# Moving each row's inverse deviation into the expert stage, and loading the first chunk of a recurrence by row blocks

## The chip, the cores and the metric

The program runs on one core of a Trainium2 chip. The metric is the device time of one execution in microseconds (us), lower is better; a change is judged by the median over runs.

## The reference: what is computed

A block of three layers on x of 4096 tokens by 256 features, fp32. `_layernorm` has no weights: (x - mean) / sqrt(var + 1e-5).

```python
x = L0_attn_u
x = x + 0.5 * _L0_ffn_ref(_layernorm(x, axis=-1), L0_ffn_Wr, L0_ffn_W1, L0_ffn_b1, L0_ffn_W2, L0_ffn_b2)
x = x + _L0_attn_ref(_layernorm(x, axis=-1), L0_attn_A_real, L0_attn_A_imag, L0_attn_B, L0_attn_C)
x = x + 0.5 * _L0_ffn_ref(_layernorm(x, axis=-1), L0_ffn_Wr, L0_ffn_W1, L0_ffn_b1, L0_ffn_W2, L0_ffn_b2)
```

`_L0_ffn_ref` is a mixture of eight experts: softmax of 8 router scores, the best expert alone, an MLP 256 to 1024 to 256 with gelu, times the highest probability. `_L0_attn_ref` is a linear recurrence over the 4096 tokens with 128 complex diagonal states, read out to 256 features.

## The kernel before

The order of the work is written out by hand, engine by engine, with semaphores; there is no scheduler. It has four stages: entry and routing, the first expert stage, the recurrence, and the second routing and expert stage.

**The first expert stage** (`ffn(1)`) goes over 39 tiles of up to 128 tokens sorted by expert: 32 full ones and 7 of 112 down to 16 rows. For tile q, GpSimd (POOL) has gathered the rows of x and of their records by indirect DMA six tiles ahead (`fetch`, L401). ScalarE (ACT) normalises them (L552), TensorE (PE) turns them (L1195) and makes the two products in split fp16 (L1220; L1242 to L1244), ACT makes the gelu (L587), and VectorE (DVE) splits the operands (L914, L926, L929) and makes the result (L943, L946). In this stage alone DVE then takes the mean and variance of each new row (`bn_stats`, `bn_aggr`, L949 and L950) and stores them behind the row's 256 numbers, columns D and D + 1 of a tile `og` of 258 columns. POOL scatters that tile into the DRAM tensor `x_after_ffn1`, called x1 here (`scatter`, L407). DVE's result for tile q waits for the scatter of tile q - 2, since `og` has two buffers.

**The recurrence** takes x1 back in token order. SP waits for all the scatters (L342) and then issues eight loads of 512 rows, one for each chunk c (L344), into `xs`, four row blocks of 128 tokens side by side. In partition p, block j of chunk c holds token 512 c + 128 j + p. The chunks' norms are prepared in four batches, `BATCHES = ((0, 1), (1, 3), (3, 5), (5, NC))` with NC = 8 chunks: `negative_means(k)` on DVE (L1068) and `inverse_deviations(k)` on POOL (L426 to L430) each wait for the loads of that batch's chunks. POOL adds eps, takes the power -1/2, and makes the bias `nb` and the deviation `sd`. ACT's `normalise(c)` (L604) needs bias and scale; PE's `turn_chunk` (L1276), ACT's `turned` (L613) and PE's `into_states` (L1289) follow, and then DVE's work for a chunk: a product with a rotation (L1076), two scans over the 512 tokens (L1079), a product back (L1088) and a sum (L1091). POOL carries the state from chunk to chunk (L445 to L451). DVE has the first three `negative_means` ahead of its first L1076, and the last one between the scans of chunk 0 and L1088 of chunk 0:

```python
for k in range(len(BATCHES) - 1):
    negative_means(k)
for c in range(NC):
    ...
    scan.then_inc(s_scan, 1)
    if c >= 1:
        logits_of(c - 1)
        add_y(c - 1)
    else:
        negative_means(len(BATCHES) - 1)
```

PE has 48 matmuls without a use (`idle(48, bank[2])`, L1131) between the last product of the expert stage and `turn_chunk(0)`.

## Time and profile before

| what | value |
|---|---|
| runs | 638.29, 638.38, 635.58 us; median 638.29 |
| the profiled execution's own time | 637.01 us |
| its span | 635.2 us |
| PE, DVE, ACT, POOL busy, share of the span | 89%, 74%, 64%, 45% |
| the chain that ended last, by engine | PE 72%, DVE 9%, issue 5%, DMA 4%, SP's queue 4%, ACT 3% |
| loads of x1 (SP) | 8, 516.0 KB each, 8.6 us to landing (median) |

The span is the stretch from the first to the last instruction that the profile shows; the execution's own time is 1.8 us longer. Busy shares are averages over stages with different limits, so the stages have to be read apart. The chain of waits goes back from the last instruction to whatever released it, step by step; what is not on it cost nothing in this execution, and may still come onto it when something else moves.

### The profile page before, as it was taken

The page shows a single profiled execution, that of the slowest core. Times are in us where ns is not written, and L with a number is a line of the kernel's source. Part 1 is how long each engine was busy: PE and PEld are TensorE (multiplying, and loading weights), DVE is VectorE, ACT ScalarE, POOL GpSimd, SP SyncE. Part 2 cuts the span into 40 slices and gives each one's busy share as a digit, 9 for nine tenths or more (in the row PEclk, how much of TensorE's full clock was granted, in tenths as well). Part 3 has the DMA queues.
Part 4 walks back from the last instruction along what each step waited for, and adds up shares of the span by engine and source line. Part 5 has one row for each costly group of instructions (what it writes and reads, how often), then busy time and mean ns, then how long its engine had stood idle before and what let it go on. Part 6 is the DMA issues. An engine that isn't in the chain of part 4 may idle for free.

```text
span 635.2 us, 18687 instructions
## 1 busy us (share of the span) xinstructions
PE 565.5 (89%) x6548; PEld 517.6 (81%) x6548; DVE 469.7 (74%) x1001; ACT 409.6 (64%) x966; POOL 284.7 (45%) x326
## 2 busy tenths in 40 slices
PE   6991169999999999999999997769999999999996
PEld 6890069999999999988966775669999999999985
DVE  5789997788878777777759986346766777776663
ACT  3899977766666666756266641256776667677662
POOL 0033085555545555553372133515555555555542
PEclk9555569999999999999999878769999999999999
DMA  7999022111111111120261232101111111111210
GB/s 253 369 376 344 6 83 59 46 53 52 44 44 53 50 44 50 44 52 17 74 196 68 80 106 79 44 13 50 47 50 45 51 53 50 51 45 50 44 36 1
DMA packets 34873, 51.94 MB, mean 82 GB/s; under 512 B 6747, under 2 KB 27933, under 8 KB 34528
## 3 DMA queue, kind: packets, MB, share of 16 engines
q1 hardware_dynamic: 24800, 31.93, 14.7%
q0 software_dynamic: 9984, 18.83, 10.7%
q8 instruction: 56, 0.92, 0.6%
q14 instruction: 33, 0.27, 0.1%
HBM read 37.98 MB, written 14.59 MB: 83 GB/s over the span
## 4 chain that ended last, share of the span: by engine, by line
PE 72%; DVE 9%; issue 5%; DMA 4%; SPq 4%; ACT 3%; another core or an unknown queue 2%; POOL 0%; ACTq 0%; POOLq 0%; DVEq 0%
PE banks L1220 32%; PE banks L1242 11%; PE banks L1244 11%; PE banks L1243 11%; PE banks L1195 3%; DVE weights_arena L1079 2%; DMA weights_arena<-L_attn_u 2%; PE banks L1153 2%; DMA weights_arena<-x_after_ffn 2%; SPq L307 1%; ACT weights_arena L484 1%; SPq L290 1%; ACT weights_arena L493 1%; DVE weights_arena L1076 1%
## 5 line engine op out<-in xcount | busy, mean ns | idle before, releaser
L587 ACT ACTIVATE weights_arena<-banks,b1t,inv 128x128 f32<-128x128 f32 (+7 forms) x624 | 220.8, 458 | 35.3 <-PE banks L1220 31.7
L1220 PE MATMUL banks<-weights_arena 128*128 128x128 f16 (+7 forms) x3744 | 217.6, 216 | 9.3 <-issue 7.5
L1220 PEld LDWEIGHTS banks<-weights_arena 128*128 x3744 | 204.4, 99 | 16.8 <-issue 14.7
L1242 PE MATMUL banks<-weights_arena 128*128 (+7 forms) x624 | 170.3, 273 | 0.2 <-issue 0.2
L1244 PE MATMUL banks<-weights_arena 128*128 (+7 forms) x624 | 170.1, 273 | 0.0
L1243 PE MATMUL banks<-weights_arena 128*128 (+7 forms) x624 | 170.1, 273 | 0.0
L926 DVE TENSOR_SCALAR weights_arena<-weights_arena,hscale 128x512 f16<-128x512 f32 (+4 forms) x156 | 75.2, 482 | 53.8 <-ACT weights_arena L587 49.8
L929 DVE SCALAR_TENSOR_TENSOR weights_arena<-weights_arena,hscale 128x512 f16<-128x512 f32 (+4 forms) x156 | 110.0, 705 | 5.6
L568 ACT ACTIVATE weights_arena<-banks,xscale 128x256 f16<-128x256 f32 (+7 forms) x78 | 35.6, 456 | 112.0 <-PE banks L1195 93.5
L401 POOL DMA_INDIRECT recf<-records,sorti x78 | 76.3, 979 | 23.8 <-issue 23.8
L407 POOL DMA_INDIRECT out<-weights_arena,sorti x39 | 39.5, 1013 | 92.9 <-DVE weights_arena L946 87.0
L407 POOL DMA_INDIRECT x_after_ffn<-weights_arena,sorti x39 | 39.5, 1013 | 84.8 <-DVE weights_arena L950 77.9
L914 DVE SCALAR_TENSOR_TENSOR weights_arena<-banks,xscale,weights_arena 128x256 f16<-128x256 f32 (+7 forms) x78 | 35.9, 460 | 47.1 <-issue 29.5
L1242 PEld LDWEIGHTS banks<-weights_arena 128*128 128x128 f16 (+7 forms) x624 | 62.4, 100 | 6.5 <-issue 0.5
L1244 PEld LDWEIGHTS banks<-weights_arena 128*128 128x128 f16 (+7 forms) x624 | 62.4, 100 | 6.4
L1243 PEld LDWEIGHTS banks<-weights_arena 128*128 128x128 f16 (+7 forms) x624 | 62.4, 100 | 5.6
L401 POOL DMA_INDIRECT weights_arena<-L_attn_u,sorti x39 | 46.6, 1196 | 28.9 <-DVE sorti L895 17.4
L552 ACT ACTIVATE weights_arena<-weights_arena,recf 128x256 f32<-128x256 f32 (+7 forms) x78 | 46.0, 590 | 6.2 <-DMA recf<-records,sorti 5.8
L943 DVE SCALAR_TENSOR_TENSOR weights_arena<-banks,inv,weights_arena 128x256 f32<-128x256 f32 (+7 forms) x78 | 37.4, 480 | 15.9 <-PE banks L1244 12.3
L401 POOL DMA_INDIRECT weights_arena<-x_after_ssm,sorti x39 | 39.1, 1002 | 17.0 <-issue 11.6
L946 DVE SCALAR_TENSOR_TENSOR weights_arena<-weights_arena,recf 128x256 f32<-128x256 f32 (+7 forms) x78 | 37.8, 484 | 2.8
L697 DVE SCALAR_TENSOR_TENSOR weights_arena<-weights_arena,wscale 128x2048 f16<-128x2048 f32 x16 | 37.0, 2341 | 3.3 <-ACT weights_arena L493 3.3
(216 smaller groups left out, 644.0 us busy)
## 6 DMA issues: line engine op xcount, KB each, us to landing
weights_arena<-L_ffn_W SPq DMA_DIRECT2D x16, 1024.0 KB, 12.6
weights_arena<-x_after_ffn SPq DMA_DIRECT2D x8, 516.0 KB, 8.6
weights_arena<-L_attn_u SPq DMA_DIRECT2D x8, 512.0 KB, 10.9
x_after_ssm<-weights_arena SPq DMA_DIRECT2D x8, 512.0 KB, 2.9
weights_arena<-L_ffn_b SPq DMA_DIRECT2D x2, 1024.0 KB, 5.5
recf<-records,sorti POOLq DMA_INDIRECT x78
weights_arena<-L_attn_u,sorti POOLq DMA_INDIRECT x39
x_after_ffn<-weights_arena,sorti POOLq DMA_INDIRECT x39
```

What stands on the lines that cost most here:

```text
L401: pool.indirect_dma_start(to, None, source, bass.IndirectOffsetOnAxis(ap=sorti[:, q, index:index + 1].bitcast(U32), axis=0)).then_inc(s["g ...
L407: pool.indirect_dma_start(dst, bass.IndirectOffsetOnAxis(ap=sorti[:, q, 2:3].bitcast(U32), axis=0), og[q % 2] if ph == 1 else og[q % 2][:, ...
L552: act.activation(xng[q % 2][0:w], xg[q % RING][0:w], ACT.Identity, bias=recf[0:w, q % RING, 0:1], scale=recf[0:w, q % RING, 1:2]).then_inc ...
L587: last = act.activation(hb[q % 2][:, f, 0:width(q)], src, ACT.Gelu, bias=b1t[:, bass.ds(e * FC + f, 1)], scale=inv1[:, bass.ds(e, 1)])
L926: dve.tensor_scalar(hs[q % 2][:, 0, f, of], hb[q % 2][:, f, of], sc, None, ALU.mult) \
L929: dve.scalar_tensor_tensor(hs[q % 2][:, 1, f, of], hb[q % 2][:, f, of], sc, hs[q % 2][:, 0, f, of], ALU.mult, ALU.subtract).then_inc(s["hs ...
L943: dve.scalar_tensor_tensor(o, acc, i2, b2b[0:w, bass.ds(e * D, D)], ALU.mult, ALU.add) \
L946: last = dve.scalar_tensor_tensor(o, o, recf[0:w, q % RING, 2:3], xg[q % RING][0:w], ALU.mult, ALU.add)
L1220: last = pe.matmul(acc[:, f * P:f * P + n_cols], weights[wpart * DC + d], xts[q % 2][:, xpart, d, 0:n_cols], start=(n == 0), stop=(n == 5))
L1242: pe.matmul(acc, hs[q % 2][:, 0, f, of], high, start=(f == 0), stop=False)
L1243: pe.matmul(acc, hs[q % 2][:, 0, f, of], low, start=False, stop=False)
L1244: last = pe.matmul(acc, hs[q % 2][:, 1, f, of], high, start=False, stop=(f == FC - 1))
```

## The change

In the first expert stage POOL now adds eps to the variance in column D + 1 of the tile and raises it to -1/2, in place, ahead of each scatter, so that x1 holds mean and inverse deviation. POOL's `inverse_deviations` is gone. DVE makes the bias as -mean times that column (L1068 becomes a product of two columns) and the deviation as its reciprocal; both count in `s_nb`. ACT takes its scale from `xs` itself. SP loads the first chunk in four DMAs of 128 rows, and for chunk 0 DVE and ACT go block by block. A separate semaphore after the routing's subtraction is replaced by a wait right behind it, which happens twice, once in each routing.

```diff
-            for c in range(NC):
+            for i in range(CT):
+                sp.dma_start(xs[:, i, :], x1_chunks[0][:, i, :]).then_inc(s_block[i], 16)
+            for c in range(1, NC):
                 sp.dma_start(xs[:, c * CT:(c + 1) * CT, :], x1_chunks[c]).then_inc(s_load[c], 16)
...
                 def scatter(q):
 
                     pool.wait_ge(s["o"], q + 1)
+                    if ph == 1:
+                        deviation = og[q % 2][0:width(q), D + 1:D + 2]
+                        chain.link(pool.tensor_scalar(deviation, deviation, EPS, None, ALU.add))
+                        chain.link(pool.tensor_tensor(deviation, deviation, mhalf[0:width(q), 0:1], ALU.pow))
                     pool.indirect_dma_start(dst, bass.IndirectOffsetOnAxis(ap=sorti[:, q, 2:3].bitcast(U32), axis=0),
...
-            def inverse_deviations(k):
-
-                first, last = BATCHES[k]
-                for c in range(first, last):
-                    pool.wait_ge(s_load[c], 16)
-                of = slice(first * CT, last * CT)
-                chain.link(pool.tensor_scalar(var1[:, of], xs[:, of, D + 1], EPS, None, ALU.add))
-                chain.link(pool.tensor_tensor(rs[:, of], var1[:, of], mhalf[:, of], ALU.pow))
-                pool.wait_ge(s_neg, k + 1)
-                pool.tensor_tensor(nb[:, of], nb[:, of], rs[:, of], ALU.mult).then_inc(s_nb, 1)
-                pool.tensor_tensor(sd[:, of], rs[:, of], var1[:, of], ALU.mult).then_inc(s_nb, 1)
...
             def normalise(c):
 
-                act.wait_ge(s_nb, 1 + 2 * sum(first <= c for first, last in BATCHES[1:]))
+                if c >= 1:
+                    act.wait_ge(s_nb, norms_known(c) - 1)
...
+                    if c == 0:
+                        act.wait_ge(s_nb, i + 1)
                     act.activation(uns[c % 2][:, i, :], xs[:, j, 0:D], ACT.Identity, bias=nb[:, j:j + 1],
-                                   scale=rs[:, j:j + 1]).then_inc(s_un, 1)
+                                   scale=xs[:, j, D + 1:D + 2]).then_inc(s_un, 1)
...
             def negative_means(k):
 
                 begin, end = BATCHES[k]
-                for c in range(begin, end):
+                if k == 0:
+                    for i in range(CT):
+                        dve.wait_ge(s_block[i], 16)
+                        dve.scalar_tensor_tensor(nb[:, i:i + 1], xs[:, i, D:D + 1], -1.0, xs[:, i, D + 1:D + 2], ALU.mult,
+                                                 ALU.mult).then_inc(s_nb, 1)
+                for c in range(max(begin, 1), end):
                     dve.wait_ge(s_load[c], 16)
                 of = slice(begin * CT, end * CT)
-                dve.tensor_scalar(nb[:, of], xs[:, of, D], -1.0, None, ALU.mult).then_inc(s_neg, 1)
+                if k:
+                    dve.scalar_tensor_tensor(nb[:, of], xs[:, of, D], -1.0, xs[:, of, D + 1], ALU.mult, ALU.mult).then_inc(s_nb, 1)
+                dve.reciprocal(sd[:, of], xs[:, of, D + 1]).then_inc(s_nb, 1)
```

**POOL, from the last scatter of the expert stage into the recurrence.** Lines are those of each kernel; `o_1` is DVE's finished tile, `s_load` a landed load, `pool_chain` POOL's own last instruction, `weights_arena` the memory in which `xs` and `og` lie. Before:

```order
L407 DMA x_after_ffn<-weights_arena,sorti 4096x258 [waits o_1] x6
L426 TENSOR_SCALAR var<-weights_arena 128x4 [waits s_load0]
L427 TENSOR_TENSOR rs<-var,mhalf 128x4 [waits pool_chain]
L429 TENSOR_TENSOR nb<-nb,rs 128x4 [waits s_neg,pool_chain]
L430 TENSOR_TENSOR sd<-rs,var 128x4
L426 TENSOR_SCALAR var<-weights_arena 128x8 [waits s_load2,s_load1]
```

Now:

```order
L415 TENSOR_SCALAR weights_arena<-weights_arena 32x1 [waits o_1]
L416 TENSOR_TENSOR weights_arena<-weights_arena,mhalf 32x1 [waits pool_chain]
L417 DMA x_after_ffn<-weights_arena,sorti 4096x258 [waits pool_chain]
L415 TENSOR_SCALAR weights_arena<-weights_arena 16x1 [waits o_1]
L416 TENSOR_TENSOR weights_arena<-weights_arena,mhalf 16x1 [waits pool_chain]
L417 DMA x_after_ffn<-weights_arena,sorti 4096x258 [waits pool_chain]
L441 TENSOR_TENSOR ev<-weights_arena,turn 128x1 [waits s_scan]
```

Two instructions, each waited for, now stand between a finished tile and its scatter, and nothing on POOL waits for a load of x1 any more.

**DVE, from the first load to the second chunk's product.** Before:

```order
L1068 TENSOR_SCALAR nb<-weights_arena 128x4 [waits s_load0,dve_chain]
L1068 TENSOR_SCALAR nb<-weights_arena 128x8 [waits s_load2,s_load1]
L1068 TENSOR_SCALAR nb<-weights_arena 128x8 [waits s_load4,s_load3]
L1076 TENSOR_TENSOR weights_arena<-turn,banks 128x1024 [waits s_g]
L1079 SCALAR_TENSOR_TENSOR weights_arena<-rho,state,weights_arena 128x512 [waits s_mod]
...
L1068 TENSOR_SCALAR nb<-weights_arena 128x12 [waits s_load7,s_load6,s_load5]
L1088 TENSOR_TENSOR weights_arena<-weights_arena,back 128x1024 [waits s_scan]
```

Now:

```order
L1064 SCALAR_TENSOR_TENSOR nb<-weights_arena 128x1 [waits s_load0,dve_chain]
L1064 SCALAR_TENSOR_TENSOR nb<-weights_arena 128x1 [waits s_block1]
...
L1071 RECIPROCAL sd<-weights_arena 128x4
L1070 SCALAR_TENSOR_TENSOR nb<-weights_arena 128x8 [waits s_load2,s_load1]
L1071 RECIPROCAL sd<-weights_arena 128x8
L1070 SCALAR_TENSOR_TENSOR nb<-weights_arena 128x8 [waits s_load4,s_load3]
...
L1079 TENSOR_TENSOR weights_arena<-turn,banks 128x1024 [waits s_g]
...
L1070 SCALAR_TENSOR_TENSOR nb<-weights_arena 128x12 [waits s_load7,s_load6,s_load5]
L1071 RECIPROCAL sd<-weights_arena 128x12
L1091 TENSOR_TENSOR weights_arena<-weights_arena,back 128x1024 [waits s_scan]
```

Each batch has one instruction more, the first batch waits block by block, and the waits for loads 4 and 7 stand where they stood: ahead of the first chunk's product, and ahead of its product back.

## Rows read from the trace of the kernel before

**Rows 1.** Windows, first expert stage: length, busy PE, PEld, DVE, ACT, POOL; clock, DMA, GB/s.

```profile
95.00:295.00 200.00, 196.20 (x2631) 182.59 (x2629) 158.90 (x344) 136.36 (x361) 105.85 (x104) 1.00 0.17 49
```

**Rows 2.** Timeline of POOL in that stage; columns as in Rows 7, idle before in brackets.

```profile
206.37 1.01 POOL L407 DMA_INDIRECT x_after_ffn<-weights_arena,sorti  x1 [1.55 <-DVE weights_arena L950]
207.69 1.14 POOL L401 DMA_INDIRECT weights_arena<-L_attn_u,sorti  x1 [0.30 <-issue]
209.14 0.95 POOL L401 DMA_INDIRECT recf<-records,sorti  x1 [0.30 <-issue]
212.42 1.01 POOL L407 DMA_INDIRECT x_after_ffn<-weights_arena,sorti  x1 [2.33 <-DVE weights_arena L950]
...
217.60 1.01 POOL L407 DMA_INDIRECT x_after_ffn<-weights_arena,sorti  x1 [1.55 <-DVE weights_arena L950]
```

**Rows 3.** Chain of waits around the change of stage: start us, us, what.

```profile
309.68 0.18 DVE weights_arena L950
...
309.91 0.71 issue
310.62 2.13 DMA x_after_ffn<-weights_arena,sorti
...
312.87 0.38 SPq L344
...
318.79 9.63 DMA weights_arena<-x_after_ffn
...
328.55 0.18 DVE nb L1068
```

**Rows 4.** Timeline of the vector engine, start of the recurrence.

```profile
324.18 0.17 DVE L1068 TENSOR_SCALAR nb<-weights_arena 128x8 f32<-128x8 f32 x1 [4.01 <-DMA weights_arena<-x_after_ffn]
324.26 1.22 DVE L1076 TENSOR_TENSOR weights_arena<-turn,banks 128x1024 f32<-128x1024 f32 x1
325.51 2.46 DVE L1079 TENSOR_TENSOR_SCAN weights_arena<-rho,state,weights_arena 128x512 f32<-128x512 f32 x2
...
328.63 1.22 DVE L1088 TENSOR_TENSOR weights_arena<-weights_arena,back 128x1024 f32<-128x1024 f32 x1
...
335.63 1.22 DVE L1088 TENSOR_TENSOR weights_arena<-weights_arena,back 128x1024 f32<-128x1024 f32 x1
```

**Rows 5.** Windows over the loading of x1: the last two numbers are DMA share, GB/s.

```profile
314.00:316.00 2.00, 2.00 (x20) 2.00 (x19) 1.93 (x3) 0.00 (x0) 0.00 (x0) 1.00 0.98 285
...
318.00:320.00 2.00, 1.91 (x17) 1.70 (x15) 0.00 (x1) 1.61 (x4) 0.43 (x3) 1.00 1.08 362
...
326.00:328.00 2.00, 1.86 (x5) 0.85 (x6) 1.97 (x2) 2.00 (x5) 1.89 (x3) 1.00 0.24 79
```

**Rows 6.** Timeline of all engines: PE's filler and ScalarE's first normalisation.

```profile
307.97 10.98 PE L1131 MATMUL banks<-iota_r,ident 128*128 128x128 f32 x96
...
318.39 2.07 ACT L604 ACTIVATE weights_arena<-weights_arena,nb,rs 128x256 f32<-128x256 f32 x4 [12.06 <-POOL nb L429]
```

**Rows 7.** Timeline of POOL there: start us, us, engine, line, operation, out<-in.

```profile
316.69 0.25 POOL L426 TENSOR_SCALAR var<-weights_arena 128x4 f32<-128x4 f32 x1 [5.08 <-DMA weights_arena<-x_after_ffn]
317.03 1.05 POOL L427 TENSOR_TENSOR rs<-var,mhalf 128x4 f32<-128x4 f32 x1
318.15 0.21 POOL L429 TENSOR_TENSOR nb<-nb,rs 128x4 f32<-128x4 f32 x1
...
326.75 1.22 POOL L430 TENSOR_TENSOR sd<-rs,var 128x8 f32<-128x8 f32 x1
```

**Rows 8.** Line 366 alone: the one power of a single column.

```profile
L366 POOL TENSOR_TENSOR ev<-ev,mhalf x1: 583/583/583, 14.8 to 14.8; 128x1 f32<-128x1 f32 x1
```

**Rows 9.** Lines of the vector engine: reciprocals, busy us, mean ns.

```profile
L690 DVE RECIPROCAL wscale<-bound 128x2 f32<-128x2 f32 x8 | 1.3, 166 | 0.3
```

**Rows 10.** Timeline of SP's queue: issues of 128 KB, then the next.

```profile
2.18 0.43 SPq L295 DMA_DIRECT2D weights_arena<-L_attn_B  x1
2.66 0.43 SPq L296 DMA_DIRECT2D weights_arena<-L_attn_C  x1
```

20 lines of the change are left out of this document (8 added, 12 removed).

## Prediction

> **What bounds the kernel now.** I read the windows by stage first, then the chain of waits where one stage passes into the next, then the timelines of the engines there.
>
> In the first expert stage the tensor engine is busy for 196.20 of 200 us, the vector engine for 158.90 and POOL for 105.85 [rows 1]. So POOL has room there on average. Its room inside a tile is smaller than that looks: three scatters lie 11.23 us apart, two tiles of 5.62 us. In one tile POOL goes through a scatter and two gathers in 3.72 us (206.37 to 209.14 + 0.95), and then sits idle for 2.33 or 1.55 us, 1.94 in the mean [rows 2]. Of that idle time some 0.71 us is no waiting for the tile. It lies between the tile's end and the DMA instruction, and the chain calls it issue [rows 3]. POOL's true slack is about 1.2 us a tile.
>
> At the end of this stage the chain leaves the tensor engine. It goes through the last tile's statistics, that tile's scatter (landed 2.13 us after its start), SP's loads of x1 (the first issued at 312.87), and the landing of the last load at 318.79 + 9.63 = 328.42 [rows 3]. From 314 on the DMA share is about 1 and the rate reaches 362 GB/s; after 326 it falls to 0.24 [rows 5]. The loads are bound by the transfer of 8 x 516 KB, and the whole of x1 has to make the round trip.
>
> The vector engine is tied to these loads twice. Its first product (324.26) comes right behind the batch that waits for chunk 4 (324.18). Its product back for chunk 0 (328.63) comes behind the batch that waits for chunk 7 (328.55), while the scans had ended at 327.97 [rows 3, 4]. From there the engine runs chunk after chunk with a period of 7.00 us (328.63 to 335.63) [rows 4]. What the change of stage is worth is therefore read at one point: the start of the first product back. Whatever is late there is late at the end.
>
> **The change part by part.**
>
> *Eps and power ahead of each scatter.* The add takes 0.34 us from start to start (316.69 to 317.03), the power of one column 0.58 [rows 8], and the step to the next instruction 0.07 (317.03 + 1.05 to 318.15) [rows 7]: 0.99 us for a tile, 39 times. For 38 tiles I cost it at nothing. POOL's slack of 1.2 us covers it, barely, leaving 0.2. The rows of a tile must have landed two tiles later, 11.2 us away, and a scatter would take 0.99 + 0.71 + 2.13 = 3.83 us of that. The gathers run six tiles ahead. If that cover is gone, it is the first rival. For the last tile the 0.99 us lies on the chain, ahead of the scatter that SP waits for. Less is possible: between two DMA instructions without a wait the pause is 0.31 us (207.38 to 207.69) [rows 2], so 0.40 of the 0.71 may be waking up, which POOL would then do ahead of the add. That gives 0.59. More is possible too: a POOL instruction of 0.21 us took 1.22 beside the vector engine's scans [rows 4, 7]. Held like that, the two cost 2.0 more, 2.99 in all. I take **+0.99**, since the vector engine runs short instructions just then.
>
> The hold itself: the POOL instruction that started at 326.75 ended at 327.97, the moment at which the scans ended [rows 4, 7]. The Trainium skill, SBUF — State Buffer, "Who interferes with whom", has it that a vector instruction with two SBUF inputs and a GpSimd instruction that reads SBUF take turns for whole instructions. By that rule every add and power could wait, or make the vector engine wait; the trace agrees in this one place, and the first rival carries it.
>
> A second rule speaks against the change, and here a row speaks against the rule. The power at 317.03, the first after more than a hundred DMA instructions, took 1.05 us for four columns, against 0.58 for one [rows 7, 8]: nothing was loaded ahead of it. The Trainium skill, GPSIMD Engine Reference, "Instruction dispatch", gives approximately 6 us for the first call to a freshly loaded kernel. If each switch from DMA to power paid that, 39 x 6 = 234 us, as an estimate from that page, would come on top of the sum. By the row its chance is 0.01, which lies within the slower part below.
>
> *Chunk 0 in four loads.* SP has three issues more. An issue of 128 KB takes 0.48 us from start to start (2.18 to 2.66) [rows 10]. A block of 132 KB at 362 GB/s takes 0.365. So while the four are issued, the engines get less than they can move: 4 x (0.48 - 0.365) = **+0.46** for every later chunk. The bounds are 0, if what follows fills the gap, and 3 x 0.48 = 1.44, if all the issue time shows.
>
> *POOL's norms removed.* For chunk 0 they lay between 316.69 and ACT's start at 318.39 [rows 6, 7], 1.70 us, and blocks let ACT start earlier still. I cost this at **0**. The tensor engine's filler runs until 307.97 + 10.98 = 318.95 whatever comes [rows 6], and the vector engine's first product waits for chunk 4, its product back for chunk 7. The cover is the load itself. If it were gone, the filler would be late next, and the gain would be some tenths.
>
> *Vector engine.* A reciprocal in each batch, 0.17 us [rows 9]; the one of the last batch is on the path: **+0.17** (0.1 to 0.3). The product that replaces the change of sign costs the same. The wait behind the routing's subtraction I cost at nothing: next on that engine in the second routing is a wait for the tensor engine's counts, and in the first one the weights still occupy ACT.
>
> **Sum.** 0.99 + 0.46 + 0.17 = +1.62 us, between 0.7 and 4.7 by the ends. Against the profiled execution's own 637.01 (span 635.2) this is 638.6. That execution lies 1.28 below the median, 638.29, of runs between 635.58 and 638.38, so the sum on the median would be 639.9. I put the forecast between the two: **639.2**. One measurement of this kernel tells about 0.5%, 3.2 us, from no change.
>
> **The rivals.** *POOL becomes the bound of the expert stage* (clearly slower). New work of 0.99 in a slack of 1.2 leaves 0.2 us a tile. If add and power meet the vector engine's long instructions and wait, on average, more than that, POOL falls back tile by tile. It can do so by some 5 us in all before a scatter or a gather is missed, that is by 0.15 on each of 33 tiles. So it decides from about 0.35 us of extra waiting a tile. At 0.65 us it would cost 33 x 0.45 - 5, some +10: 649. For it: the hold of 1.0 us [rows 7] and 158.90 of 200 us of vector work [rows 1]. Against it: a tile's add comes right when the vector engine has ended that tile and has to wait anyway, and POOL catches up where the small tiles have no gathers left.
>
> *The earlier start of chunk 0 is carried through.* If the vector engine's waits for chunks 4 and 7 were not the ones that decide, the path would run over ACT and the tensor engine. It would gain what the filler allows: nothing before 318.95, and of the 2.07 us in which ACT paces four blocks about a third of a microsecond. That is -0.4 in all: 636.6. Against it: the landing at 328.42, with the scans over at 327.97 [rows 3, 4].
>
> **Chances.** The forecast's case 0.80, POOL as the bound 0.12, the earlier start 0.08. The range leaves out POOL's 649 and reaches from the lowest run with the low sum (635.58 + 0.7 = 636.3, which takes in the second rival) to the highest run with the high sum (638.38 + 4.7, about 643). Of the first case I give 0.04 to more than 3.2 us, so slower is 0.12 + 0.04 less a little for a mild bound, 0.15; faster 0.03, for a shift of the runs alone; the rest, 0.82, is no difference.
>
> **What would show it.** Right: add and power 39 times at about 0.25 and 0.58 us; the last scatter starting about 1 us later behind its tile; the last load landing about 1.4 us later, near 329.9; the first product back near 330.2, with the same 7.00 us to the next; ACT's first normalisation more than a microsecond earlier, and the first transpose still right behind the filler. Wrong: a first product back earlier than 328.63; POOL without idle time before its scatters in the middle of the expert stage, with vector or tensor engine waiting for a scatter or a gather; a tile period above 5.62 us.

## Result and the profile after

The changed kernel is slower. It takes 646.82 us (median of 10 runs, 641.94 to 654.62) against 637.22 us for the kernel before (10 runs, 634.57 to 638.38) in the same comparison. The medians lie 9.6 us apart. The ratio is 1.0143, interval 1.0116 to 1.017; it goes by the fast runs alone, so without the one at 654.62. The profiled execution of the changed kernel took 643.11 us (span 641.3), one of its shorter ones. The median of the kernel before lies between 636.57 and 637.70 us in four of the six comparisons of this study and at 645.14 and 647.12 us in the other two. The chip is not shown to be the reason, as one comparison of each kind has the same chip number. So every ratio below is against the kernel before in the same comparison.

The two traces, stretch by stretch (the end of a tile is the end of its `bn_aggr`; the first tile of all ends at 103.4 to 106.0 us in every profile of this study, of the kernel before or of any other, so that difference of 2.0 us can't be put down to the change):

| stretch | before, us | after, us | difference |
|---|---|---|---|
| start to the end of the first tile | 103.5 | 105.5 | +2.0 |
| end of tile 0 to end of tile 31 (full tiles) | 175.6 | 178.2 | +2.6 |
| tiles 32 to 38 (the small ones) | 30.8 | 31.5 | +0.7 |
| end of tile 38 to SP's first load | 3.0 | 4.7 | +1.7 |
| first load to the first product back | 15.8 | 16.1 | +0.3 |
| to the first gelu of the second expert stage | 90.1 | 88.1 | -2.0 |
| second expert stage and the end | 216.5 | 217.2 | +0.7 |

The -2.0 in the sixth row is none of the change's either: in the profiles of this study that stretch takes between 86.4 and 92.1 us, with the norms made as before or as now.

Timeline of POOL in the middle of the first expert stage, changed kernel (start us, us, line, operation; idle time before and its end in brackets); it answers to [rows 2]:

```profile
205.52 1.18 POOL L417 DMA_INDIRECT x_after_ffn<-weights_arena,sorti  x1 [0.83 <-POOL weights_arena L416]
207.01 1.01 POOL L407 DMA_INDIRECT weights_arena<-L_attn_u,sorti  x1 [0.31 <-issue]
208.32 1.17 POOL L407 DMA_INDIRECT recf<-records,sorti  x1 [0.30 <-issue]
209.51 0.25 POOL L415 TENSOR_SCALAR weights_arena<-weights_arena 128x1 f32<-128x1 f32 x1
209.84 0.57 POOL L416 TENSOR_TENSOR weights_arena<-weights_arena,mhalf 128x1 f32<-128x1 f32 x1
211.24 1.11 POOL L417 DMA_INDIRECT x_after_ffn<-weights_arena,sorti  x1 [0.83 <-POOL weights_arena L416]
```

POOL waits for no other engine here. Where [rows 2] show 1.55 and 2.33 us of idle time before a scatter, the add now follows the gather at once, and the only pauses of any length are 0.83 us between the power and the scatter and 0.3 between the DMA instructions. Two scatters lie 5.72 us apart (205.52 to 211.24).

POOL's groups in the changed kernel from 100 to 316 us (line, operation, count, busy us, mean ns, idle before), and its waits (us, times, longest):

```profile
L417 POOL DMA_INDIRECT x_after_ffn<-weights_arena,sorti x38 | 45.5, 1197 | 34.0 <-POOL weights_arena L416 29.8 <-issue 4.3
L416 POOL TENSOR_TENSOR weights_arena<-weights_arena,mhalf 128x1 f32<-128x1 f32 (+7 forms) x39 | 24.4, 625 | 3.2
L415 POOL TENSOR_SCALAR weights_arena<-weights_arena 128x1 f32<-128x1 f32 (+7 forms) x39 | 10.4, 265 | 9.3 <-DVE weights_arena L946 8.6
```

```profile
POOL x_after_ffn L417 <- POOL weights_arena L416: 29.8, 36, 0.8
...
POOL weights_arena L415 <- DVE weights_arena L946: 8.6, 5, 4.3
```

POOL waits for a finished tile 5 times in 39. In the kernel before it was 37 times:

```profile
POOL x_after_ffn L407 <- DVE weights_arena L950: 77.9, 37, 4.2
```

The windows of the first expert stage answer to [rows 1] (one of them, and the sum over 95 to 295 us: PE 194.32 where it was 196.20, POOL 142.49 where it was 105.85):

```profile
200.00:250.00 50.00, 49.63 (x654) 45.28 (x652) 37.92 (x78) 32.51 (x86) 36.26 (x43) 1.00 0.16 48
...
sum 200.00, PE 194.32 PEld 176.49 DVE 153.76 ACT 133.22 POOL 142.49; mean PE 38.86 PEld 35.30 DVE 30.75 ACT 26.64 POOL 28.50
```

The chain of waits at the end of that stage, changed kernel (start us, us, what); it answers to [rows 3]:

```profile
305.23 3.08 issue
308.31 2.63 DMA x_after_ffn<-weights_arena,sorti
...
311.17 0.48 DVE weights_arena L939
...
314.56 1.09 POOL x_after_ffn L417
315.69 0.23 POOL weights_arena L415
315.93 0.07 issue
316.00 0.73 POOL weights_arena L416
316.78 0.73 issue
317.51 2.31 DMA x_after_ffn<-weights_arena,sorti
319.93 0.33 SPq L348
...
326.83 8.79 DMA weights_arena<-x_after_ffn
335.75 0.21 DVE nb L1070
335.96 0.14 DVE sd L1071
336.10 1.09 DVE weights_arena L1091
```

POOL and its scatters are now on the chain for the last tiles: the result at 311.17 waited for a scatter, and the last tile (ended at 315.21) starts its own add only at 315.69, behind the scatter of the tile before. Its scatter starts 2.30 us after the tile's end, where it was 0.77 [rows 3]. From the first load on, the stretch is nearly what it was (+0.3 us).

### The profile page after: what moved, and what is told of

Read it like the earlier page. It is cut to its first block, busy times and chain, and to the rows that moved or that the text cites. A ratio compares the mean times of both kernels' runs of the same rounds, so it can differ in the third digit from the quotient of the medians.

```text
span 641.3 us, 18752 instructions
## 1 busy us (share of the span) xinstructions
PE 567.5 (88%) x6548; PEld 515.1 (80%) x6548; DVE 468.4 (73%) x1008; ACT 410.7 (64%) x966; POOL 317.8 (50%) x388
## 4 chain that ended last, share of the span: by engine, by line
PE 74%; DVE 10%; issue 7%; ACT 3%; DMA 3%; SPq 1%; POOL 1%; DVEq 0%; POOLq 0%; ACTq 0%
PE banks L1223 31%; PE banks L1245 10%; PE banks L1247 10%; PE banks L1246 10%; PE banks L1156 4%; PE banks L1198 3%; PE banks L1128 2%; DVE weights_arena L1082 2%; ACT weights_arena L478 1%; DMA weights_arena<-x_after_ffn 1%; ACT weights_arena L487 1%; PE banks L1323 1%; DVE weights_arena L1056 1%; DVE weights_arena L1091 1%; DVE weights_arena L1079 1%
## 5 line engine op out<-in xcount | busy, mean ns | idle before, releaser
L581 ACT ACTIVATE weights_arena<-banks,b1t,inv 128x128 f32<-128x128 f32 (+7 forms) x624 | 223.3, 455 | 69.5 <-PE banks L1223 55.1
L1223 PE MATMUL banks<-weights_arena 128*128 128x128 f16 (+7 forms) x3744 | 212.9, 215 | 9.9 <-issue 8.5
L407 POOL DMA_INDIRECT recf<-records,sorti x78 | 79.6, 1020 | 23.8 <-issue 23.8
L417 POOL DMA_INDIRECT x_after_ffn<-weights_arena,sorti x39 | 46.7, 1196 | 34.8 <-POOL weights_arena L416 30.6
L407 POOL DMA_INDIRECT weights_arena<-L_attn_u,sorti x39 | 45.0, 1155 | 29.0 <-DVE sorti L891 17.4
L407 POOL DMA_INDIRECT weights_arena<-x_after_ssm,sorti x39 | 39.2, 1005 | 17.0 <-issue 11.6
```

Of the source, the lines that this page charges most:

```text
L407: pool.indirect_dma_start(to, None, source, bass.IndirectOffsetOnAxis(ap=sorti[:, q, index:index + 1].bitcast(U32), axis=0)).then_inc(s["g ...
L417: pool.indirect_dma_start(dst, bass.IndirectOffsetOnAxis(ap=sorti[:, q, 2:3].bitcast(U32), axis=0), og[q % 2] if ph == 1 else og[q % 2][:, ...
L581: last = act.activation(hb[q % 2][:, f, 0:width(q)], src, ACT.Gelu, bias=b1t[:, bass.ds(e * FC + f, 1)], scale=inv1[:, bass.ds(e, 1)])
L1223: last = pe.matmul(acc[:, f * P:f * P + n_cols], weights[wpart * DC + d], xts[q % 2][:, xpart, d, 0:n_cols], start=(n == 0), stop=(n == 5))
```

## The experiments

Two measures from the profiles go with each run. *Pauses* are the tensor engine's: over the 31 tiles that follow the first one, each step between the starts of two successive matmuls that is longer than 0.17 us, less 0.11 (the ordinary step of the second product; 0.056 in the first), added up. *Two tiles* is the mean length of two tiles between the ends of tiles 8 and 30. The stage is the time from the end of tile 0 to that of tile 31. These measures come from one profiled execution a run; the ratio comes from all the runs of a comparison. The only profile of the kernel before is from a comparison in which it took 637 us.

| run | against before | stage, us | pauses, us | stage less pauses | two tiles, us |
|---|---|---|---|---|---|
| before | | 175.6 | 4.5 | 171.1 | 11.34 |
| after | 1.0143 (1.0116 to 1.017) | 178.2 | 9.1 | 169.1 | 11.56 |
| blocks alone | 1.0016 (0.9975 to 1.0058) | 177.7 | 8.2 | 169.6 | 11.55 |
| power alone | 1.0125 (1.0063 to 1.0188) | 186.1 | 15.5 | 170.6 | 12.11 |
| no add | 1.0152 (1.0081 to 1.0222) | 183.9 | 11.8 | 172.1 | 11.89 |
| gathers between | 1.0209 (1.014 to 1.0278) | 183.3 | 12.7 | 170.6 | 11.88 |
| power aside | 1.0018 (0.9992 to 1.0044) | 176.3 | 6.5 | 169.8 | 11.41 |
| late scatter | 1.003 (0.9999 to 1.0061) | 178.2 | 8.0 | 170.2 | 11.53 |
| twelve tiles | 1.0068 (1.0036 to 1.0101) | 179.5 | 8.5 | 171.0 | 11.76 |
| fills | 1.0143 (1.0101 to 1.0186) | 183.5 | 10.1 | 173.4 | 11.87 |
| next tile | 1.0308 (1.026 to 1.0356) | 181.9 | 12.4 | 169.5 | 11.76 |
| wait for x | 1.0082 (1.005 to 1.0113) | 178.2 | 9.4 | 168.9 | 11.61 |
| wait for half | 1.0037 (1.0005 to 1.0068) | 178.1 | 9.3 | 168.8 | 11.65 |
| wait for both | 1.0108 (1.0055 to 1.0162) | 179.2 | 7.3 | 171.8 | 11.67 |
| third gather | 1.1581 (1.1507 to 1.1655) | 259.0 | 79.2 | 179.8 | 16.18 |
| SP load | 1.0107 (1.0062 to 1.0152) | 182.7 | 11.3 | 171.4 | 11.82 |
| split block | 0.9842 (0.9796 to 0.9889) | 170.3 | 0.0 | 170.3 | 11.03 |
| power and wait | 1.0184 (1.0124 to 1.0244) | 179.8 | 9.2 | 170.7 | 11.64 |
| power, split | 1.0097 (1.0059 to 1.0136) | 177.5 | 9.3 | 168.2 | 11.46 |
| blocks, split | 0.9926 (0.9893 to 0.9958) | 170.6 | 0.0 | 170.6 | 11.01 |

One column moves less than the others: the stage less the tensor engine's pauses is 168 to 173 us in every run but the one with a third gather, while the stage itself goes from 170 to 186. So most of what a kernel loses or wins in this stage, it loses or wins in pauses of the tensor engine. In the kernel before, the changed kernel and the run with fills, 84 of the 89 steps counted are 0.2 to 0.6 us long; in the kernel before all 22 lie in the second half of the first product, where the program has no wait. The profile calls most of them issue.

Not all of a ratio is this stage's, though. In the two comparisons where the kernel before takes 645 and 647 us, the second expert stage and the end take 219 to 228 us in every profile, against 215 to 219 in the others, and no run changes that code. The gathers between and the power and wait have the longest of them, 228.2 and 228.4 us, so part of their loss may lie there.

### Which part of the change

**Blocks alone.** The kernel before, with chunk 0 in four loads:

```diff
-            for c in range(NC):
+            for i in range(CT):
+                sp.dma_start(xs[:, i, :], x1_chunks[0][:, i, :]).then_inc(s_load[0], 16)
+            for c in range(1, NC):
...
```

> The kernel before, with chunk 0 loaded in four row blocks and nothing else changed. Both theories put the loss in the first expert stage, so both expect no difference from the kernel before: -0.5 to +1.0 us, the first product back some 0.3 us later behind the first load's issue. If the loss sat in the loads, +3 us or more.

**Power alone.** The changed kernel, with chunk 0 in one load:

```diff
-            for i in range(CT):
-                sp.dma_start(xs[:, i, :], x1_chunks[0][:, i, :]).then_inc(s_block[i], 16)
-            for c in range(1, NC):
+            for c in range(NC):
...
-                        dve.wait_ge(s_block[i], 16)
+                        dve.wait_ge(s_load[0], 16)
```

> The changed kernel with chunk 0 in one load again: add and power ahead of each scatter remain. Both theories expect the whole loss, +8 to +10 us on the kernel before. If blocks were part of it, clearly less.

The blocks alone cannot be told from the kernel before; the power alone carries the loss, +1.25%. In its profile the stage of the full tiles takes 186.1 us where that of the blocks alone takes 177.7 in the same comparison.

### Is POOL too full?

**No add.** The changed kernel without the add of eps, 0.33 us a tile less for POOL:

```diff
-                        chain.link(pool.tensor_scalar(deviation, deviation, EPS, None, ALU.add))
```

> The changed kernel without the add: eps is left out of the first inverse deviations. Saturation (POOL has no time left in a tile: 5.43 us at the least against 5.55): the least falls to 5.10, and the loss to +2 to +4 us. Hold (each POOL instruction beside the vector engine's long ones costs the stage time): one of two is gone, the loss falls by a third at most, to +6 to +8.

**Gathers between.** The changed kernel with the two gathers put between power and scatter, so that the pause behind the power costs POOL nothing:

```diff
                 for q in range(NT):
+                    if ph == 1:
+                        deviations(q)
+                        if q + RING < NT:
+                            fetch(q + RING)
                     scatter(q)
-                    if q + RING < NT:
+                    if ph == 2 and q + RING < NT:
                         fetch(q + RING)
...
```

> The changed kernel with the two gathers put between the power and the scatter, so that the scatter's wait for the power is over before its turn. Saturation: POOL's least time for a tile falls by about 0.5 to 4.9 us, and the loss to +2 to +3 us. Hold: the same instructions at nearly the same places, the loss stays at +8 to +10.

Neither helped (+1.5% and +2.1%), although POOL had room again in the full tiles: with the gathers between, it waited for a finished tile 19 times, 28.0 us in all, and without the add 29 times, 23.6 us. The power alone has room too: 17 times, 16.4 us. A POOL without slack is therefore not the whole cause, and this theory, my first one, fell.

### Work, reads or lateness?

**Power aside.** The kernel before, with an add and a power of one column in every tile that nothing waits for:

```diff
                     if q + RING < NT:
                         fetch(q + RING)
+                    if ph == 1:
+                        aside = var1[0:width(q), 0:1]
+                        chain.link(pool.tensor_scalar(aside, mhalf[0:width(q), 0:1], 1.0, None, ALU.add))
+                        chain.link(pool.tensor_tensor(aside, aside, mhalf[0:width(q), 0:1], ALU.pow))
```

> The kernel before, with an add and a power of one column on POOL in every tile of the first expert stage, on a spare column, behind the tile's gathers; the scatter is as before and waits for neither. POOL's own work for a tile is that of the changed kernel, and so is what it reads. If the two instructions disturb the other engines by their being there (a hold), or if POOL's time for a tile decides, the stage stays long: +1.2% to +2% against before, two tiles in 11.8 to 12.2 us. If what counts is that the scatter starts later behind its tile, this kernel is like before: within 0.4%, two tiles in 11.2 to 11.5 us.

**Late scatter.** The kernel before, gathers ahead of the scatter:

```diff
+                    if ph == 1 and q + RING < NT:
+                        fetch(q + RING)
                     scatter(q)
-                    if q + RING < NT:
+                    if ph == 2 and q + RING < NT:
                         fetch(q + RING)
```

> The kernel before, without add and power, with the gathers of the tile six ahead put in front of the scatter, so that each scatter starts about 2.7 us later behind its tile. If a later scatter is what lengthens the stage: +1% to +2%. If it is the add and the power (a hold, or POOL's time): within 0.4% of before. If any shift between the engines can put them into another repeating pattern: the periods of the tiles show one that differs from 11.2 us for two tiles from the first tiles on, and the sign is open.

**Twelve tiles.** The changed kernel with add and power in tiles 12 to 23 alone:

```diff
-                    if ph == 1:
+                    if ph == 1 and 12 <= q < 24:
                         deviation = og[q % 2][0:width(q), D + 1:D + 2]
```

> The changed kernel with add and power in tiles 12 to 23 of the first expert stage alone; in the other 27 tiles the column keeps the variance, so part of the norm is left out. If the two instructions cost what they cost tile by tile (a hold, POOL's time, a later scatter): two tiles take 11.2 to 11.5 us up to tile 11, 11.8 to 12.2 in tiles 12 to 23, and 11.2 to 11.5 again behind them; in all +0.3% to +0.6% against before. If they only push the engines into another pattern that then keeps itself up: the period stays long behind tile 24, and in all it is +0.7% or more.

**Fills.** The changed kernel with four fills of an unread tile in place of add and power:

```diff
-                        chain.link(pool.tensor_scalar(deviation, deviation, EPS, None, ALU.add))
-                        chain.link(pool.tensor_tensor(deviation, deviation, mhalf[0:width(q), 0:1], ALU.pow))
+                        for _ in range(4):
+                            chain.link(pool.memset(unread[:], 0.0))
...
```

> The changed kernel with four fills of a 32-column tile that nobody reads in place of add and power, linked as these are and ahead of the scatter; the inverse deviation is left out. POOL reads nothing from SBUF there, and the scatter is later by some 1.5 us as in the changed kernel. If POOL's reads beside the vector engine's are the cause: within 0.4% of before. If the scatter's delay, or POOL's time, is the cause: +1% to +2%, as with the power.

These four, from one comparison, are the core of the study. POOL's work, with its reads, costs next to nothing when it stands behind the gathers (+0.2%, an interval that takes in no change). A scatter that starts late costs little (+0.3%, just not clear of no change). But instructions that read nothing, put ahead of POOL's block of DMA instructions (the scatter and the two gathers), cost as much as the change (+1.4%). POOL was not full in that run: it waited for a finished tile 29 times in the full tiles, 23.9 us. So it is neither what the add and the power do nor the lateness of the scatter alone; what is left of these four is that the whole block starts later behind the finished tile. How much later is not what I expected: in the mean over tiles 3 to 30 the scatter starts 0.82 us behind the tile's end in the kernel before, 1.55 with fills and 2.40 in the changed kernel. The twelve tiles show that it is paid tile by tile: from tile 12 to tile 23 the ends lie 6.02 us apart in the mean (between 5.89 and 6.17), where it is 5.64 from tile 0 to tile 12 and 5.59 from tile 25 to tile 31, and the loss is +0.7%, some 4 us or 0.36 a tile.

The Trainium skill, SBUF — State Buffer, "Who interferes with whom", which the prediction drew on, has a vector instruction with two SBUF inputs contend with a GpSimd instruction that reads SBUF, and not with one that only writes it. By that rule the power aside would have been slow and the fills fast; the runs show the reverse, so this is not the mechanism here.

Timeline of the run with fills, tensor engine, ScalarE and POOL, one after the other (the first rows are the first product of a tile, 48 matmuls in two halves of 24):

```profile
183.41 2.56 PE L1223 MATMUL banks<-weights_arena 128*128 128x128 f16 x43
186.19 0.44 PE L1223 MATMUL banks<-weights_arena 128*128 128x128 f16 x5 [0.22 <-issue]
...
184.08 0.59 ACT L546 ACTIVATE weights_arena<-weights_arena,recf 128x256 f32<-128x256 f32 x1
186.44 2.92 ACT L581 ACTIVATE weights_arena<-banks,b1t,inv 128x128 f32<-128x128 f32 x8 [1.76 <-PE banks L1223]
...
183.23 1.04 POOL L408 DMA_INDIRECT weights_arena<-L_attn_u,sorti  x1 [0.30 <-issue]
184.57 0.95 POOL L408 DMA_INDIRECT recf<-records,sorti  x1 [0.30 <-issue]
186.32 0.68 POOL L416 MEMSET unread<- 128x32 f32 x4 [0.80 <-DVE weights_arena L946]
```

Two things happen to the tensor engine while POOL is at its gathers (183.23 to 185.52) and just behind them. It stops inside a product, after 43 of 48 matmuls, and goes on at 186.19, 0.67 us behind the end of the second gather. And its signal comes late: the 24th matmul starts at about 183.41 + 23 x 0.056 = 184.70 and is over at some 184.9, yet ScalarE, idle since 184.67, is let into the gelu of that half only at 186.44. The trace's signal times say the same: 186.29 for a modelled end of 184.91. From the end of tile 0 to that of tile 31 of the kernel before I set each signal of the tensor engine beside the modelled end of its matmul. Of 33 signals whose matmul ended outside the stretch from POOL's second DMA instruction of a block to 0.6 us behind its last one, none was more than 0.3 us late; of 91 inside it, 63 were, by up to 1.77 us. In the run with fills it was none of 37 outside. In the changed kernel it was 6 of 71, all six while POOL was at the scatter or between it and the first gather. The pauses are tied to POOL in the same way. In the kernel before every one of the 22 ends 0.41 to 0.76 us behind the end of a second gather, a stretch of a third of a microsecond a tile; with fills 30 of 34 end 0.3 to 0.8 us behind one. (One of the 22: the matmuls stop at 193.97 and go on at 194.41, and the gather had ended at 193.72.) In the changed kernel it is 14 of 33; most of its pauses, 20, lie in the second product, and 8 between the transposes and the first product, where the program has waits. The Trainium skill, Perfetto Trace Analysis, "Summary: the profiler window per engine type", has it that the tensor engine's end is estimated and not observed, so a late signal may also be a late matmul; the trace agrees with its model where POOL is not at a DMA, with signals 0.01 us behind the modelled end in the median.

### The place of POOL's block

**Next tile.** The changed kernel; when tile q is done, POOL scatters tile q - 1, gathers, and then makes add and power of tile q:

```diff
-                    scatter(q)
+                    if ph == 2:
+                        scatter(q)
+                    elif q >= 1:
+                        pool.wait_ge(s["o"], q + 1)
+                        scatter(q - 1)
                     if q + RING < NT:
                         fetch(q + RING)
+                    if ph == 1:
+                        deviations(q)
+                if ph == 1:
+                    scatter(NT - 1)
...
```

> The changed kernel with the same add and power on the same column, but with another order on POOL: when tile q is finished, POOL first issues the scatter of tile q - 1 (whose power was made a tile earlier) and the two gathers, and then makes add and power for tile q. POOL has the same work, the scatter of a tile starts a whole tile later, and the block of three DMA instructions starts as early behind a finished tile as in the kernel before. If the change loses because that block of three is shifted against the tensor engine's tile (its signals are held back while POOL is at the second and third DMA instruction): two tiles in 11.2 to 11.5 us, and within 0.5% of before. If POOL's work, its reads or a late scatter are the cause: +1.2% or more, as the changed kernel.

**Wait for x, wait for half, wait for both.** The kernel before, no work added, POOL's block waiting for a later event of the vector engine (in the second and third for `hsplit` of `q * 2 + 5` and `q * 2 + 6`):

```diff
                 for q in range(NT):
+                    if ph == 1 and q + 3 < NT:
+                        pool.wait_ge(s["xt"], q + 4)
                     scatter(q)
```

> The kernel before with nothing added but one wait: in the first expert stage POOL's block (scatter, two gathers) waits for the vector engine's next instruction too, the split of x, so the block starts some 1.3 us later behind a finished tile. No add, no power, no other POOL work. If the shift of the block is the cause: 11.7 to 12.1 us for two tiles, +1.0% to +1.6%, the half-0 signal of the first product 1 to 2 us late in every tile. If POOL's work or its reads are the cause: within 0.4% of before.

> As the run with the wait for the split of x, but waiting for the split of the first half of h: the block starts some 3 us later than in the kernel before. By the held signals: the held stretch then begins behind the half-0 signal and takes the half-1 signal of the first product; the stage lies between, 11.2 to 11.9 us for two tiles, 0% to +1.2%. If only lateness counts: worse than the wait for the split of x, +1.5% or more.

> As above, waiting for the split of the second half of h: the block starts some 4.3 us later than in the kernel before. By the held signals: the held stretch lies on the second product and the transposes, the two signals of the first product are free; within 0.5% of before, 11.0 to 11.5 us for two tiles, a gain of up to 0.5% if the signals decide and the gathers still land in time; a loss if they don't, with ScalarE's normalisation waiting for a gather. If only lateness counts: worst of the three, +2% or more.

The wait for x is a delay without any work, and it costs: +0.8%, less than the 1.0% to 1.6% I expected, with two tiles in 11.61 us. Its scatter starts 2.04 us behind the finished tile, 1.22 later than before, so the fills with 0.73 lose more by a smaller delay. Later still is not steadily worse: +0.4% with the wait for the half, at 3.32 us. The loss does not grow in step with the delay; that the place counts is shown, a rule for which place costs how much is not. With the wait for both, +1.1%, a new wait shows, ScalarE's for the gathers (here, us in total, times, longest):

```profile
ACT weights_arena L554 <- DMA recf<-records,sorti: 25.0, 20, 3.6
```

The next tile was my attempt to keep the power and restore the block's place, and it failed in all (+3.1%). Where nothing else waits, its pairs of tiles mostly took 11.3 to 11.6 us, about what the kernel before takes; but a scatter that starts a whole tile later is waited for, as `og` has two buffers (vector engine, 107 to 290 us):

```profile
DVE weights_arena L950 <- DMA x_after_ffn<-weights_arena,sorti: 7.9, 6, 2.7
```

The seven small tiles, which come faster (30.8 us in the kernel before), take 41.5 us here.

### POOL's DMA instructions or the transfers?

**Third gather.** The kernel before with one more gather on POOL in every tile, 2 KB of records into a spare tile:

```diff
                         fetch(q + RING)
+                    if ph == 1:
+                        if q:
+                            pool.wait_ge(aside, 16 * q)
+                        pool.indirect_dma_start(var1[:, 0:4], None, rec_dram[1], bass.IndirectOffsetOnAxis(
+                            ap=sorti[:, q, 1:2].bitcast(U32), axis=0)).then_inc(aside, 16)
...
```

> The kernel before with one DMA instruction more on POOL in every tile of the first expert stage: behind the two gathers it gathers the 128 records of the tile that is just done (16 bytes a row) once more, into a spare tile that nobody reads there. (A semaphore is freed for it as the change does.) If POOL's DMA instructions themselves hold the tensor engine's signals: the held stretch is about 1.3 us longer and takes the signals of the first product too; two tiles in 11.7 to 12.2 us, +1% to +2%. If the transfers count: 2 KB more a tile, within 0.4%.

**SP load.** The same bytes by a load of SP:

```diff
+            for q in range(NT):
+                sp.wait_ge(S[1]["o"], q + 1)
+                if q:
+                    sp.wait_ge(aside, 16 * q)
+                sp.dma_start(var1[:, 0:4], rec_dram[1][P * (q % NJ):P * (q % NJ + 1)]).then_inc(aside, 16)
             for k in range(RING):
                 sp.wait_ge(S[1]["scat"][k], 16 * in_slot(k))
...
```

> The kernel before with the same 2 KB more in every tile, but fetched by SP with a plain load behind each finished tile; POOL has nothing more to do. If POOL's DMA instructions hold the signals: within 0.4% of before, two tiles in 11.2 to 11.5 us. If any further transfer of many small rows beside the tensor engine costs: like the third gather, +1% to +2%.

**Split block.** The kernel before, with a wait between the scatter and the gathers:

```diff
                     scatter(q)
+                    if ph == 1 and q + 2 < NT:
+                        pool.wait_ge(s["hsplit"], q * 2 + 5)
                     if q + RING < NT:
                         fetch(q + RING)
```

> The kernel before with POOL's block cut in two: the scatter right behind the finished tile, the two gathers only when the vector engine has split the first half of h, some 3 us later. POOL has no new work. If the place of the DMA instructions in the tensor engine's tile decides, the time changes though nothing is added: which signals are then held is the second product's behind the scatter, little, and the half-1 signal behind the gathers; I expect 0% to +1%, with some waits of ScalarE for a gather. If only POOL's work or a late scatter counts: within 0.3% of before.

**Power and wait.** The changed kernel with that wait behind the power, ahead of the whole block:

```diff
                         chain.link(pool.tensor_tensor(deviation, deviation, mhalf[0:width(q), 0:1], ALU.pow))
+                        if q + 2 < NT:
+                            pool.wait_ge(s["hsplit"], q * 2 + 5)
```

> The changed kernel with one wait more and nothing less: behind add and power POOL waits for the vector engine's split of the first half of h before it issues the scatter and the gathers. Everything on POOL starts later than in the changed kernel. If the place of the block decides: faster than the changed kernel, as the run that waited for this split without a power, +0.3% to +0.9% against before. If lateness or POOL's work decides: +1.4% or more.

A fourth DMA instruction in a row costs 15.8%, about 100 us. By the profiles the full tiles of this stage are 83 us longer (259.0 us against 175.6) and the small ones 9; the tensor engine's pauses are 79.2 us where they were 4.5. POOL meanwhile waits 94.0 us, 18 times, for a finished tile. The size was beyond anything I expected. The same bytes through SP cost +1.1%, against my "within 0.4%". So an extra transfer is not free, but as a DMA instruction of POOL it costs some fifteen times as much.

The split block is the surprise on the good side: -1.6%, and no pause in its profile. Power and wait was a miss (+1.8% where I expected less than the changed kernel). Its profile says why that run does not test the place of the block: POOL came to the wait late and seldom waited there (4 times, 4.6 us in all), and ScalarE waited for gathers (14.1 us, 17 times).

### The change with the better place

**Power, split** and **blocks, split.** The changed kernel, and the blocks alone, each with the wait of the split block between scatter and gathers:

```diff
                     scatter(q)
+                    if ph == 1 and q + 2 < NT:
+                        pool.wait_ge(s["hsplit"], q * 2 + 5)
```

> The changed kernel with POOL's block cut as in the split block: add, power and scatter behind the finished tile, the two gathers when the vector engine has split the first half of h. If the gathers' place was what the change lost: -0.5% to -1.5% against before. If the power costs by itself, in the tile or at the end of the stage: within 0.5% of before, and 0.5% to 1.5% behind the run without it.

> The split block again, with chunk 0 in four loads as in the change, and the norms in the recurrence as before: everything of the run beside it but the power. -0.7% to -1.7% against before, two tiles in 10.9 to 11.2 us.

Blocks and split run in 632.46 us (8 runs) against 637.46 for the kernel before, -0.7%, and so beat it in a second comparison. The split block without the four loads took about as long (635.47 us), but there the kernel before took 645.14, hence its -1.6%. With the power the gain is gone, +1.0%. The timelines of POOL show the reason; first power and split, then blocks and split:

```profile
219.07 1.16 POOL L407 DMA_INDIRECT recf<-records,sorti  x1 [0.30 <-issue]
220.25 0.25 POOL L415 TENSOR_SCALAR weights_arena<-weights_arena 128x1 f32<-128x1 f32 x1
220.59 0.57 POOL L416 TENSOR_TENSOR weights_arena<-weights_arena,mhalf 128x1 f32<-128x1 f32 x1
221.98 1.31 POOL L417 DMA_INDIRECT x_after_ffn<-weights_arena,sorti  x1 [0.83 <-POOL weights_arena L416]
223.60 1.00 POOL L407 DMA_INDIRECT weights_arena<-L_attn_u,sorti  x1 [0.31 <-DVE weights_arena L927]
```

```profile
220.18 1.01 POOL L409 DMA_INDIRECT x_after_ffn<-weights_arena,sorti  x1 [1.11 <-issue]
221.87 0.98 POOL L403 DMA_INDIRECT weights_arena<-L_attn_u,sorti  x1 [0.68 <-DVE weights_arena L933]
223.15 0.94 POOL L403 DMA_INDIRECT recf<-records,sorti  x1 [0.30 <-issue]
```

With the power POOL has no time left in a tile: the add follows the gather, the three DMA instructions mostly stand in a row again with 0.31 us between them, and the wait for the half binds in 9 of the 31 tiles. Without it the wait binds in every tile. The rows show one of its short pauses, 0.68 us between scatter and gather; about every other tile has 1.3 to 1.9, and the gathers start 2.16 us after the scatter in the mean instead of 1.32 [rows 2]. I had thought of 3 us; less is enough. The groups of the tensor engine's first product, 107 to 274 us, in the kernel before, in the run with fills and with blocks and split (busy us, mean ns, idle before):

```profile
L1220 PE MATMUL banks<-weights_arena 128*128 128x128 f16 (+1 forms) x1420 | 87.4, 219 | 1.7 <-issue 0.7
```

```profile
L1223 PE MATMUL banks<-weights_arena 128*128 128x128 f16 x1355 | 84.8, 219 | 5.1 <-issue 4.7
```

```profile
L1224 PE MATMUL banks<-weights_arena 128*128 128x128 f16 (+2 forms) x1463 | 85.8, 219 | 0.0
```

A matmul takes the same 219 ns in all three; the pauses are what came and went.

## Why the prediction was wrong

The forecast, 639.2 us and no difference, was wrong, and its range ended at 643.0. Step by step:

- **The step that failed:** "For 38 tiles I cost it at nothing. POOL's slack of 1.2 us covers it". Already the sum of POOL's own time was short. My 3.72 us, 0.99 and 0.71 make 5.42 us a tile and leave 0.2; the rows above make 5.72, with longer DMA instructions (1.197 in the mean for the scatter, 1.013 before) and 0.83 instead of 0.71 ahead of the scatter, and that is more than the 5.62 of a tile. But slack on POOL was also the wrong cover to look at, as runs in which POOL had room lose as much. The instructions moved three DMA instructions against the tensor engine's tile, and that costs pauses of the tensor engine: about 0.36 us a tile, 32 x 0.36 = 11.5 as an estimate from the twelve tiles, of the order of the 9.6 between the medians. The tile period of the changed kernel is 5.78 us by the table, where the kernel before has 5.67; a longer period was among my signs of being wrong. I had reasoned about who waits for the scatter and the gathers, found nobody (rightly: the vector engine's waits for a scatter come in the last tiles alone), and stopped there.
- **The rival** "POOL becomes the bound of the expert stage", to which I gave 0.12, came nearest, with 649 against 646.82, and POOL without idle time was seen as it said. That its number comes so near is luck, as its mechanism was not what decided: add and power took 265 and 625 ns, about their price, without the extra 0.35 us from which it should decide, and without the add, or with fills, POOL had room and the loss stayed. A full POOL does matter in one respect, shown by the last pair of runs: it leaves no freedom to place the DMA instructions.
- **The last tile's +0.99** was mis-sized: 1.53 (2.30 against 0.77). The small tiles come faster than POOL's new round, so the last add stands behind the scatter of the tile before.
- **Four loads +0.46 and the reciprocal +0.17:** from the first load to the first product back +0.33 in the profile (16.09 against 15.76), and the blocks alone cannot be told from nothing.
- **POOL's norms at 0:** as forecast. The first normalisation started 2.3 us after SP's first load instead of 5.5, and the first product back gained nothing by it.
- **Hold and first call:** the hold was not the mechanism (above). And a power right behind DMA instructions took 0.57 us for one column, so no switch from DMA to power was paid for. The Trainium skill, GPSIMD Engine Reference, "Instruction dispatch", gives approximately 6 us for the first call to a freshly loaded kernel; the trace shows no such wait in any tile.

**What stays open.** That the place and the row of POOL's DMA instructions count is shown in both directions, with no work added: +0.8% by a wait ahead of the block, -0.7% (with the four loads) and -1.6% by a wait inside it. Whether the wait inside helps because it cuts the row of three or because it shifts the gathers is told apart in part: with fills the gathers start as late behind the finished tile (2.86 us in the mean, 2.99 in blocks and split) and end as late (5.19 and 5.23), and yet the pauses are 10.1 us against none. So later gathers alone do not help; no run cuts the row and leaves the gathers where they were. The path by which a DMA instruction of POOL stops the tensor engine is not shown either. The late signals of the first product are not the price themselves: blocks and split have them 0.75 us late in the mean on both halves and lose nothing. Last, the profiled execution of the changed kernel shows 3.3 us of the loss in the tiles and 1.7 behind the last one, less than the 9.6 between the medians; no other execution of it was profiled, so where the rest lies is not shown.

## What to carry to other kernels

When an instruction is put ahead of a gather or scatter on POOL, ask not only whether POOL has time but where in the other engines' tile its DMA instructions will then fall. Look for pauses of the tensor engine inside a product, called issue, and compare the stage with and without them before believing in slack. A bare wait between two of POOL's DMA instructions is a cheap thing to try; here it gained 0.7% and 1.6%, as long as POOL had the time to wait.

## What the hardware showed that I had not expected

- One more indirect DMA on POOL in a row of three, 2 KB a tile, cost about 100 us in 39 tiles (747.08 us against 645.14); the same bytes through SP cost 7 us (1.1%).
- The tensor engine pauses inside a product, mostly 0.2 to 0.6 us from one start to the next, and its signals come up to 2.70 us late (in the changed kernel, a half that ended at 127.20 and was signalled at 129.90) while POOL is in a row of DMA instructions or just behind it. All 22 pauses of the kernel before ended 0.41 to 0.76 us behind the end of POOL's second gather. The Trainium skill, SBUF — State Buffer, "Who interferes with whom", says "PE and ACT never wait on anyone" at the SBUF ports; the measurement shows waits of the tensor engine that come and go with POOL's DMA instructions, though not that SBUF is where they arise.
- A DMA instruction of POOL that waits for the power starts 0.83 us behind it, against 0.30 us between two DMA instructions and about 0.08 between add and power.
